# Smaller first segments in a rank-sorted segment reduction, with the id split in two parts

## The chip, the cores and the metric

The kernel runs on one core of a Trainium2 chip. The metric is the device time of one execution in microseconds; the time given for a kernel is the median over several runs.

## The reference

400,000 edges with 32 features each belong to 12,500 nodes (`src` is the node of an edge, in no order that helps). For each node the edges' features are summed, their maximum and mean are taken, and a two-layer network is applied and added to the input. The layer norm `h` in the source is not used by the result.

```python
row = edge_index[0]
seg_sum = jax.ops.segment_sum(edge_attr, row, num_segments=N)
seg_max = jax.ops.segment_max(edge_attr, row, num_segments=N)
cnt = jax.ops.segment_sum(jnp.ones((edge_attr.shape[0], 1)), row, num_segments=N)
seg_mean = seg_sum / jnp.maximum(cnt, 1.0)
seg_max = jnp.where(cnt > 0, seg_max, 0.0)
h = jnp.concatenate([seg_sum, seg_max, seg_mean, u[batch]], axis=1)
return x + (jax.nn.relu(h @ W1 + b1) @ W2 + b2)
```

## The kernel before, in words

**Tiles and chunks.** The 3125 tiles of 128 edges (one per partition) form 125 chunks of 25 tiles; a chunk is five groups of five tiles. An id is split into an owner (the partition, 0 to 127) and a block (0 to 97): lines 712 to 719 on VectorE (DVE) and line 607 on ScalarE, for all 3125 columns at once, before anything else needs them.

**Ranks and scatter.** For each edge the kernel finds its rank, the number of earlier edges of the same node in the same segment. One-hot rows (`make_hot`, L731) go through matmuls on TensorE (L464, L477, L480, L504, L508, L510), ScalarE copies intermediate results (L622, L630, L643, L645), and DVE picks the rank (L740) and makes the row number `rank x 12544 + node` (L747, L752, `make_positions`). GpSimd (POOL) then sends each tile's 128 edges with one indirect DMA (L443) to those rows of `sorted_rows` in HBM. A plane is the set of rows of one rank, 1568 KB. The position buffer of a group is free again when the scatters of that group in the chunk before have landed (`edges_sent`), so positions can be at most four groups ahead of the scatters.

**Segments.** `SEGMENTS` (line 18) lists (chunks, ranks, parts). Ranks are counted anew in each segment, and each segment has planes of its own, `ranks + 1` of them. When a segment is complete, its planes are read back in windows (`load_half`, L323) and folded, beside the ranks of a later segment: a pair of windows of `ranks / parts` planes per chunk, TensorE summing (L535), DVE masking and raising (L789, L794), taking the maximum over planes (L811, `take_ranks`) and adding the sums (L837). The fold begins LEAD = 3 chunks after the segment's end (SP_LEAD = 1 for the loads) and takes 7 chunks per part. The last segment is folded after all scatters, and the two-layer network follows on it.

**Zero fills.** Planes must be zero before scatters go to them. SyncE (SP) issues the fills (L313): all planes of segment 0 first, then the edge loads of chunk 0, then from chunk 1 on six fills per chunk, between the edge loads (L317), through 17 chunks. POOL waits for counts of them at the starts of segments 0, 1, 2 and 3 (lines 427 to 433).

**Order.** Each engine runs the same walk over segments and chunks (`run_chunks`), with loops that are unrolled by the number of parts; an engine works strictly in the order of its own program. The waits between engines are semaphores.

```python
SEGMENTS = [(4, 8, 1), (13, 14, 1), (57, 36, 3), (24, 18, 2), (17, 15, 1), (10, 12, 1)]
...
                    if s == 0:
                        pool.wait_ge(first_filled, q * (ranks[0] * 16) + ranks[0] * 16)
                    if s == 1:
                        pool.wait_ge(early_filled, q * (EARLY * 16) + EARLY * 16)
```

Of the kernel before, what the change touches and what calls it, by code (L numbers as in the profile page):

```python
# [17 lines left out]
SEGMENTS = [(4, 8, 1), (13, 14, 1), (57, 36, 3), (24, 18, 2), (17, 15, 1), (10, 12, 1)]  # L18
# [9 lines left out]
assert BASE[-1] <= PLANES  # L28


def build(nc, x, src, edge_attr, u, w1, b1, w2, b2, out, rows):
# [35 lines left out]
    for s in range(1, SEGS):  # L67
        assert SEGMENTS[s][0] >= LEAD + ROUNDS * parts[s - 1]

    assert first[1] == 4 and first[1] + 1 + ROUNDS * parts[0] <= 13 and first[2] == 17  # L70
# [12 lines left out]
    PAIRS = ROUNDS * sum(parts)  # L83
    last_steps = 1 + len(levels(depth[LAST]))
# [10 lines left out]
    with ctx:  # L95
# [46 lines left out]
        left_t = sb("left_t", [P, BLOCKS], FP32)  # L142
# [46 lines left out]
        owner_paired = sem("owner_paired")  # L189
        results_cleared = sem("results_cleared")  # L190
# [90 lines left out]
        def pair_at(s, q, r, j):  # L281

            return (s, q * PAIRS + (r * parts[s] + (pair_base[s] + j)), r * 2, j * depth[s],
                    q * STEPS + (r * (parts[s] * pair_steps[s]) + (step_base[s] + j * pair_steps[s])))

        def run_chunks(eng, q, lead, chunk):
# [21 lines left out]
        def _(sp):  # L308
# [27 lines left out]
            with sp.Fori(0, end) as q:  # L336
# [9 lines left out]
                def chunk(c, at, n, s, pair):  # L346
                    done = early_filled if s == 0 else \
                        middle_filled if s == 1 and (n is not None or pair is not None) else \
                        late_filled if s == 1 or (s == 2 and (n is not None and n < (FILL_CHUNKS + 1) * GROUPS)) else None
                    if n == 0:  # L350
                        done = None
                    for k in range(GROUPS):
                        if n != 0:
                            sp.wait_ge(edges_sent[k], c * (16 * GROUP))
                        load_group(c, at, k)
                        if done is not None:
                            fill(at * FILLS + (BASE[1] - FILLS + k), done)
                            if k == GROUPS - 1:
                                fill(at * FILLS + (BASE[1] - 1), done)
                        if pair is not None and k in (2, 4):  # L360
                            of, p, f, r, _ = pair
# [46 lines left out]
        def _(pool):  # L408
# [42 lines left out]
        def _(pe):  # L451
# [5 lines left out]
            with pe.Fori(0, end) as q:  # L457
# [27 lines left out]
                def turn_counts(s):  # L485
                    if s > 0:
                        pe.wait_ge(sum_folded, q * (PAIRS * 2) + (pair_base[s] * 2 + 2))
                    nc.tensor.transpose(count_ps, seg_count[:, :], ident_f[0:BLOCKS, 0:BLOCKS])\
                        .then_inc(count_turned, 1)
# [38 lines left out]
                def sum_ranks(pair, h, a, z):  # L528
                    s, p, _, _, _ = pair
                    if a == 0:  # L530
                        pe.wait_ge(win_loaded[h], p * 16 + 16)
                        pe.wait_ge(left_step, q * (3 * SEGS) + (3 * s + 3))
                        pe.wait_ge(sum_folded, p * 2 + (h + 2))
# [70 lines left out]
        def _(act):  # L604
            end = end_register(act, "act_end")
            act.wait_ge(split_done, 3)
            nc.scalar.activation(owner_2[:, :, :], owner.unsqueeze(2).to_broadcast([P, TILES, 2]), ACT.Copy)\
                .then_inc(owner_paired, 1)

            with act.Fori(0, end) as q:  # L610
# [41 lines left out]
                run_chunks(act, q, LEAD, chunk)  # L652
# [45 lines left out]
        def _(dve):  # L698
            end = end_register(dve, "dve_end")
            nc.vector.memset(x_sb[P - 32:P, :], 0.0).then_inc(x_cleared, 1)  # L700
# [11 lines left out]
            nc.vector.tensor_copy(src_f[:, :], src_i).then_inc(split_done, 1)  # L712
            dve.wait_ge(split_done, 1)
            nc.vector.tensor_scalar(src_i, src_f[:, :], -(BLOCKS - 1) / 2, 1.0 / BLOCKS, ALU.add, ALU.mult)\
                .then_inc(split_done, 1)
            dve.wait_ge(split_done, 2)
            nc.vector.tensor_copy(owner, src_i).then_inc(split_done, 1)
            dve.wait_ge(split_done, 3)
            nc.vector.scalar_tensor_tensor(block_2[:, :, :], owner.unsqueeze(2).to_broadcast([P, TILES, 2]),
                                           -float(BLOCKS),  # L720
                                           src_f[:, :].unsqueeze(2).to_broadcast([P, TILES, 2]),
                                           ALU.mult, ALU.add).then_inc(split_done, 1)
            dve.wait_ge(const_cast, 4)
            dve.wait_ge(split_done, 4)
            dve.wait_ge(owner_paired, 1)

            with dve.Fori(0, end) as q:
# [28 lines left out]
                def take_counts(s):  # L756
                    done = q * (3 * SEGS) + 3 * s
                    dve.wait_ge(count_turned, q * SEGS + (s + 1))
                    nc.vector.tensor_scalar(left_t[:, :], count_ps, -float(BASE[s]), None, ALU.add).then_inc(left_step, 1)
                    dve.wait_ge(left_step, done + 1)  # L760
                    nc.vector.tensor_tensor(left_sum[:, :], left_sum[:, :], left_t[:, :], ALU.add)
                    nc.vector.reduce_max(most_s[:, :], left_t[:, :], axis=AXIS_X).then_inc(left_step, 1)
# [23 lines left out]
                def raise_part(s, h, col, r, a, z, steps):  # L786
# [3 lines left out]
                                            left_t[:, bass.ds(col, SLOTS)].unsqueeze(1).to_broadcast([P, z - a, SLOTS]),  # L790
# [48 lines left out]
                def chunk(c, at, n, s, pair):  # L839
                    for g in range(GROUPS):  # L840
                        if pair is not None and g in (2, 4):
                            _, p, f, _, _ = pair
# [5 lines left out]
                        of, p, f, r, steps = pair  # L848
# [15 lines left out]
                dve.wait_ge(results_cleared, 1)  # L864
                run_chunks(dve, q, LEAD, chunk)
# [45 lines left out]
                def raise_last(f):  # L911
# [8 lines left out]
                    nc.vector.tensor_tensor(mask, left_t[:, f * SLOTS:(f + 1) * SLOTS].unsqueeze(1)  # L920
# [44 lines left out]
```

## Time and profile before

| what | value |
|---|---|
| median of 3 runs | 4190.97 us (4185.63 to 4190.98) |
| the profiled execution's own time | 4180.1 us |
| its span, first to last instruction | 4178.3 us |
| POOL busy | 3038.9 us (73%) |
| TensorE busy | 2923.4 us (70%) |
| DVE busy | 2473.6 us (59%) |
| ScalarE busy | 1833.3 us (44%) |
| mean granted TensorE clock | 0.692 of full speed |

The profile shows one execution. Its page lists busy times, the chain of work that ended last and the costliest groups of instructions; the trace behind it lists single instructions in order of time (start, duration, engine, line, output and inputs, and in brackets the idle time before it with what ended that), waits, and DMA issues with their time to landing.

### The profile page before, as it was taken

The numbers are of one execution on the slowest core, as the hardware profiler recorded it, in microseconds if no ns is written. First come the engines' busy times: TensorE is split into PE (matmuls) and PEld (weight loads), VectorE is DVE, ScalarE is ACT, GpSimd is POOL, SyncE is SP. The second block draws the span as 40 slices with busy tenths as digits, with TensorE's granted clock in tenths as the row PEclk, the third lists the DMA queues.
The fourth block names the chain that finished last, engine by engine and source line by source line (L and its number), as shares of the span: only waits on it lengthen the run. The fifth ranks groups of instructions, "written<-read, shape, count | busy, mean of one in ns | idle before, by whom it ended". The sixth has DMA issues, their size and how long they took to land.

```text
span 4178.3 us, 86445 instructions
## 1 busy us (share of the span) xinstructions
PE 2923.4 (70%) x19960; PEld 2194.7 (53%) x19960; DVE 2473.6 (59%) x10140; ACT 1833.3 (44%) x5899; POOL 3038.9 (73%) x3143
## 2 busy tenths in 40 slices
PE   5677668876666666666666677777876777767857
PEld 3455446654444444444444456666654565546635
DVE  5466438863333333333333368888875777748867
ACT  4444444454444444444444444444444444444435
POOL 5777777777777777777777777777777777777740
PEclk7578558875555555555555578888886888759868
DMA  7899974411111111111111143443322333224334
GB/s 296 332 380 377 345 281 119 119 26 26 26 26 25 26 25 26 25 26 26 26 26 26 49 114 106 119 119 107 105 80 67 94 86 95 65 62 135 113 91 134
DMA packets 410044, 454.49 MB, mean 109 GB/s; under 512 B 65002, under 2 KB 381460, under 8 KB 409620
## 3 DMA queue, kind: packets, MB, share of 16 engines
q1 hardware_dynamic: 309876, 401.37, 29.3%
q0 software_dynamic: 100000, 51.40, 5.1%
q14 instruction: 127, 1.04, 0.1%
q8 instruction: 41, 0.67, 0.1%
HBM read 221.50 MB, written 231.02 MB: 108 GB/s over the span
## 4 chain that ended last, share of the span: by engine, by line
POOL 47%; issue 22%; DVE 12%; PE 9%; DMA 6%; POOLq 1%; ACT 1%; DVEq 1%; SPq 1%; ACTq 0%
POOL sorted_rows L443 47%; DVE peak_ps L811 4%; DMA sorted_rows<-edges,position 3%; DMA edges<-in_edge_attr 2%; PE misc_ps L535 2%; DVE raised L794 2%; PE start_ps L504 2%; DVE picked L740 1%; PE place_ps L508 1%; DVE hot_owner L731 1%; PE same_ps L477 1%; PE place_ps L510 1%; DVE raised L823 1%; DMA sorted_rows<-zeros 1%; PE same_ps L480 1%
## 5 line engine op out<-in xcount | busy, mean ns | idle before, releaser
L443 POOL DMA_INDIRECT sorted_rows<-edges,position x3125 | 3030.1, 970 | 984.3 <-issue 969.6
L508 PE MATMUL place_ps<-start_sb,lent 98*128 98x128 bf16 x3125 | 853.9, 273 | 979.8 <-DVE rank_f L740 979.3
L622 ACT ACTIVATE start_sb<-start_ps 98x128 bf16<-98x128 f32 x3125 | 867.5, 278 | 1196.9 <-PE place_ps L510 574.6
L740 DVE CUSTOM_DVE_ANT_0 picked<-place_ps,hot_owner 128x128 bf16<-128x128 f32 x3125 | 864.0, 289 | 399.5 <-PE place_ps L510 346.1
L504 PE MATMUL start_ps<-hot_owner,hot_block 128*98 128x128 bf16 x3125 | 939.8, 301 | 181.7 <-ACT start_sb L622 136.9
L508 PEld LDWEIGHTS place_ps<-start_sb,lent 98*128 98x128 bf16 x3125 | 389.2, 125 | 1077.3 <-DVE rank_f L740 1060.1
L510 PE MATMUL place_ps<-hot_owner,lent 128*128 128x128 bf16 x3125 | 867.6, 278 | 0.0
L504 PEld LDWEIGHTS start_ps<-hot_owner,hot_block 128*98 128x98 bf16 x3125 | 468.1, 150 | 757.7 <-ACT start_sb L622 638.2
L752 DVE SCALAR_TENSOR_TENSOR position<-rank_c,src_f 128x5 int32<-128x5 f32 x625 | 103.7, 166 | 1188.8 <-DMA sorted_rows<-edges,position 1149.3
L480 PE MATMUL same_ps<-lent 98*128 98x128 bf16 x3125 | 699.2, 282 | 0.0
L643 ACT ACTIVATE lent<-hot_t_ps 98x256 bf16<-98x256 bf16 x625 | 239.6, 383 | 1027.9 <-PE hot_t_ps L464 1024.2
L464 PE MATMUL hot_t_ps<-ident_b,hot_block 128*98 128x128 bf16 x3125 | 616.8, 272 | 24.2 <-DVE hot_owner L731 23.2
L535 PE MATMUL misc_ps<-win,ident_f 128*128 128x224 f32 x2548 | 633.1, 406 | 0.0
L535 PEld LDWEIGHTS misc_ps<-win,ident_f 128*128 128x128 f32 x2548 | 550.3, 225 | 17.1
L630 ACT ACTIVATE lent<-same_ps 128x512 bf16<-128x512 f32 x1250 | 541.8, 434 | 0.3
L477 PE MATMUL same_ps<-later_b,ident_b 128*128 128x512 bf16 x1250 | 513.4, 411 | 0.0
L464 PEld LDWEIGHTS hot_t_ps<-ident_b,hot_block 128*98 128x98 bf16 x3125 | 410.5, 167 | 35.1 <-DVE hot_owner L731 24.4
L480 PEld LDWEIGHTS same_ps<-lent 98*128 98x128 bf16 x3125 | 385.5, 132 | 0.8 <-issue 0.8
L510 PEld LDWEIGHTS place_ps<-hot_owner,lent 128*128 128x128 bf16 x3125 | 385.0, 123 | 0.0
L811 DVE TENSOR_TENSOR peak_ps<-raised,peak_ps 128x448 f32<-128x448 f32 x525 | 329.8, 628 | 16.2
L794 DVE SCALAR_TENSOR_TENSOR raised<-peak_ps,win 128x896 f32<-128x896 f32 (+2 forms) x224 | 332.6, 1485 | 7.7
L731 DVE TENSOR_TENSOR hot_owner<-owner,iota_b 128x640 bf16<-128x640 bf16 x625 | 304.7, 488 | 0.0
(82 smaller groups left out, 1732.1 us busy)
## 6 DMA issues: line engine op xcount, KB each, us to landing
sorted_rows<-zeros SPq DMA_DIRECT2D x110, 1568.0 KB, 17.4
win<-sorted_rows SPq DMA_DIRECT2D x56, 1344.0 KB
edges<-in_edge_attr SPq DMA_DIRECT2D x625, 80.0 KB
sorted_rows<-edges,position POOLq DMA_INDIRECT x3125
win<-sorted_rows SPq DMA_DIRECT2D x28, 1008.0 KB
win<-sorted_rows SPq DMA_DIRECT2D x14, 1680.0 KB
win<-sorted_rows SPq DMA_DIRECT2D x14, 1568.0 KB
win<-sorted_rows SPq DMA_DIRECT2D x14, 896.0 KB
```

The costliest lines, as they stand in the source:

```text
L443: nc.gpsimd.indirect_dma_start(out=rows[:, :], out_offset=bass.IndirectOffsetOnAxis(ap=position[:, t:t + 1], axis=0), in_=edges[:, k, j * ...
L464: last = nc.tensor.transpose(hot_t_ps[0:BLOCKS, j * P:(j + 1) * P], hot_block[:, slot * GROUP + j, :], ident_b[:, :])
L477: nc.tensor.matmul(same_ps[:, a * P:z * P].rearrange("p (j m) -> p j m", m=P), ident_b[:, :], later_b[:, :].unsqueeze(1).to_broadcast([P, ...
L480: last = nc.tensor.matmul(same_ps[:, j * P:(j + 1) * P], hot, hot, start=False, stop=j in (BANK_TILES - 1, GROUP - 1), skip_group_check=True)
L504: nc.tensor.matmul(start_ps[0:BLOCKS, 0:P], hot_block[:, t, :], hot_owner[:, t, :], start=False, stop=False, skip_group_check=True).then_i ...
L508: nc.tensor.matmul(place_slot(j), hot_block_t[:, slot, j * P:(j + 1) * P], start_sb[:, j, :], start=True, stop=False)
L510: nc.tensor.matmul(place_slot(j), earlier[:, slot, j * P:(j + 1) * P], hot_owner[:, t, :], start=False, stop=True).then_inc(place_ready, 1)
L535: last = nc.tensor.matmul(side_sums[h], ident_f[:, :], win[:, h, r, :], start=(r == 0), stop=(r == depth[s] - 1))
L622: nc.scalar.activation(start_sb[:, j, :], start_ps[0:BLOCKS, 0:P], ACT.Copy)\
L630: nc.scalar.activation(earlier[:, slot, a * P:z * P], same_ps[:, a * P:z * P], ACT.Relu)\
L740: nc.vector.tensor_tensor_reduce(out=picked[:, j, :], in0=place_slot(j), in1=hot_owner[:, t, :], scale=1.0, scalar=0.0, op0=ALU.mult, op1= ...
L811: nc.vector.tensor_tensor(peak, raised[:, :, r, :], prior, ALU.max).then_inc(unit_step, 1)
```

## The change

The first two segments become (2 chunks, 6 ranks) and (7, 10) instead of (4, 8) and (13, 14); the third becomes (65, 39, 3) instead of (57, 36, 3), so that it ends at chunk 74 as before, with 13 planes per window instead of 12. Both first segments are folded beside the third (`BESIDE`): segment 0 in chunks 12 to 18, segment 1 in chunks 19 to 25. Segment 2 is folded beside segment 3 in chunks 77 to 97, as before. `left_t` gets a second buffer. SP fills 6 planes first instead of 8, and issues six more fills directly behind the edge loads of chunk 0; in later chunks two fills follow the first edge load and one each of the others. The ids are split for the first 50 columns (`HEAD`, two chunks) at the start; the rest is split behind chunk 1 (`split_rest` on DVE, `pair_rest` on ScalarE). POOL clears `run_sum` and `run_max` behind the split of the head, and clears `x_sb`, which DVE did.

```diff
-SEGMENTS = [(4, 8, 1), (13, 14, 1), (57, 36, 3), (24, 18, 2), (17, 15, 1), (10, 12, 1)]
+SEGMENTS = [(2, 6, 1), (7, 10, 1), (65, 39, 3), (24, 18, 2), (17, 15, 1), (10, 12, 1)]
+
+BESIDE = [[], [], [0, 1], [2], [3], [4]]
...
+    HEAD = SEGMENTS[0][0] * CHUNK
...
-    EARLY, MIDDLE, REMAIN = 3 * FILLS, 8 * FILLS, 6 * FILLS
+    EARLY, MIDDLE, REMAIN = 2 * FILLS, 7 * FILLS, 8 * FILLS
...
-                ahead = lead if s > 0 else 1
+                ahead = lead if BESIDE[s] else 1
...
-                if s > 0:
-                    k = parts[s - 1]
+                for of in BESIDE[s]:
+                    k = parts[of]
                     with eng.Fori(0, ROUNDS) as r:
                         for j in range(k):
-                            chunk(q * CHUNKS + (r * k + (a + j)), r * k + (a + j), None, s, pair_at(s - 1, q, r, j))
+                            chunk(q * CHUNKS + (r * k + (a + j)), r * k + (a + j), None, s, pair_at(of, s, q, r, j))
                     a += ROUNDS * k
                 if z > a:
                     with eng.Fori(a, z) as c:
                         chunk(q * CHUNKS + c, c, None, s, None)
+                if s == 0 and behind_first is not None:
+                    behind_first()
...
                         load_group(c, at, k)
-                        if done is not None:
-                            fill(at * FILLS + (BASE[1] - FILLS + k), done)
-                            if k == GROUPS - 1:
-                                fill(at * FILLS + (BASE[1] - 1), done)
+                        for i in range(k, FILLS, GROUPS):
+                            if done is not None and n != 0:
+                                fill(at * FILLS + (BASE[1] + i), done)
...
+                    if n == 0:
+                        for i in range(FILLS):
+                            fill(BASE[1] + i, done)
...
+            pool.wait_ge(split_done, 4)
             nc.gpsimd.memset(run_sum[:, :, :], 0.0)
             nc.gpsimd.memset(run_max[:, :, :], -FLT_MAX).then_inc(results_cleared, 1)
+            pool.wait_ge(results_cleared, 1)
+            nc.gpsimd.memset(x_sb[P - 32:P, :], 0.0).then_inc(x_cleared, 1)
...
+                def pair_rest():
+                    act.wait_ge(rest_split, q * 3 + 2)
+                    nc.scalar.activation(owner_2[:, HEAD:, :], owner[:, HEAD:].unsqueeze(2)
+                                         .to_broadcast([P, TILES - HEAD, 2]), ACT.Copy).then_inc(rest_paired, 1)
...
+                def split_rest():
+
+                    nc.vector.tensor_scalar(src_i[:, HEAD:], src_f[:, HEAD:], -(BLOCKS - 1) / 2, 1.0 / BLOCKS,
+                                            ALU.add, ALU.mult).then_inc(rest_split, 1)
+                    dve.wait_ge(rest_split, q * 3 + 1)
+                    nc.vector.tensor_copy(owner[:, HEAD:], src_i[:, HEAD:]).then_inc(rest_split, 1)
+                    dve.wait_ge(rest_split, q * 3 + 2)
+                    nc.vector.scalar_tensor_tensor(block_2[:, HEAD:, :],
+                                                   owner[:, HEAD:].unsqueeze(2).to_broadcast([P, TILES - HEAD, 2]),
+                                                   -float(BLOCKS),
+                                                   src_f[:, HEAD:].unsqueeze(2).to_broadcast([P, TILES - HEAD, 2]),
+                                                   ALU.mult, ALU.add).then_inc(rest_split, 1)
+                    dve.wait_ge(rest_split, q * 3 + 3)
+                    dve.wait_ge(rest_paired, q + 1)
+                    dve.wait_ge(results_cleared, 1)
+
+                run_chunks(dve, q, LEAD, chunk, split_rest)
```

DVE's start before: the id split (`src_f`, `win`, `raised`, `block`) for all columns, then the first one-hot rows.

```order
L712 CAST src_f<-win 128x3125
L714 TENSOR_SCALAR win<-src_f 128x3125
L717 CAST raised<-win 128x3125
L719 SCALAR_TENSOR_TENSOR block<-raised,src_f 128x6250
L727 UNCONDITIONAL_BRANCH
L862 MEMSET left_sum 128x98
L863 MEMSET most_p 128x1
L731 TENSOR_TENSOR hot_block<-block,iota_b 128x490
L731 TENSOR_TENSOR hot_owner<-owner,iota_b 128x640
```

The same place after the change:

```order
L727 CAST src_f<-win 128x50
L729 TENSOR_SCALAR win<-src_f 128x50
L732 CAST raised<-win 128x50
L734 SCALAR_TENSOR_TENSOR block<-raised,src_f 128x100
L738 CAST src_f<-win 128x3075
L743 UNCONDITIONAL_BRANCH
L878 MEMSET left_sum 128x98
L879 MEMSET most_p 128x1
L747 TENSOR_TENSOR hot_block<-block,iota_b 128x490
L747 TENSOR_TENSOR hot_owner<-owner,iota_b 128x640
```

Four instructions over all columns have become four over 50 columns (100 for the pairs) and one conversion of the rest.

DVE at the end of segment 0's loop before (the last row of the loop's position, the loop's end, and the next chunk's first picks):

```order
L747 TENSOR_SCALAR rank_c<-rank_f 128x5
L749 REGISTER_ALU
L751 REGISTER_ALU
L752 ISA
L752 SCALAR_TENSOR_TENSOR position<-rank_c,src_f 128x5
L302 REGISTER_ALU
L302 COMPARE_AND_BRANCH
L739 ISA
L740 ISA picked,rank_f<-place_ps,hot_owner 128x128
```

The same place after the change; the position is that of chunk 1's first group:

```order
L768 SCALAR_TENSOR_TENSOR position<-rank_c,src_f 128x5
L309 REGISTER_ALU
L309 COMPARE_AND_BRANCH
L882 TENSOR_SCALAR win<-src_f 128x3075
L884 ISA
L885 CAST raised<-win 128x3075
L886 REGISTER_ALU
L887 SCALAR_TENSOR_TENSOR block<-raised,src_f 128x6150
L892 REGISTER_ALU
L893 REGISTER_ALU
L755 ISA
L756 ISA picked,rank_f<-place_ps,hot_owner 128x128
```

Three instructions over 3075 columns, with their waits, now stand between two groups of the walk.

SP's start before (`sorted_rows<-zeros` is a fill, `edges<-in_edge_attr` an edge load):

```order
L313 DMA sorted_rows<-zeros 256x1x1568 x8
L317 DMA edges<-in_edge_attr 128x160 x5
L302 UNCONDITIONAL_BRANCH
L302 ISA
L317 ISA
L317 DMA edges<-in_edge_attr 128x160
L313 ISA
L313 DMA sorted_rows<-zeros 256x1x1568
```

And after the change:

```order
L322 DMA sorted_rows<-zeros 256x1x1568 x6
L326 DMA edges<-in_edge_attr 128x160 x5
L322 DMA sorted_rows<-zeros 256x1x1568 x6
L309 UNCONDITIONAL_BRANCH
L360 ISA
L326 DMA edges<-in_edge_attr 128x160
L322 DMA sorted_rows<-zeros 256x1x1568 x2
L326 DMA edges<-in_edge_attr 128x160
```

Two fills fewer stand ahead of the first edge loads, and six more between them and chunk 1's first.

## Rows read from the trace of the kernel before

**Rows 1.** The page: the chain that ended last, by engine, and one costly group.

```profile
POOL 47%; issue 22%; DVE 12%; PE 9%; DMA 6%; POOLq 1%; ACT 1%; DVEq 1%; SPq 1%; ACTq 0%
...
L535 PE MATMUL misc_ps<-win,ident_f 128*128 128x224 f32 x2548 | 633.1, 406 | 0.0
```

**Rows 2.** View of line L443: durations min/median/max in ns; idle before, us, times.

```profile
L443 POOL DMA_INDIRECT sorted_rows<-edges,position x3125: 954/958/7069, 41.4 to 4023.0; - x196
...
  issue: 969.6, 3077
```

**Rows 3.** POOL in order of time: start us, duration us, what, [idle before].

```profile
6.87 2.71 POOL L422 MEMSET run_max<- 128x3136 f32 x1
41.36 1.14 POOL L443 DMA_INDIRECT sorted_rows<-edges,position  x1 [31.78 <-issue]
...
3062.16 0.96 POOL L443 DMA_INDIRECT sorted_rows<-edges,position  x1 [0.31 <-issue]
...
4022.97 0.96 POOL L443 DMA_INDIRECT sorted_rows<-edges,position  x1 [0.30 <-issue]
```

**Rows 4.** The chain that ended last, in order of time: sixth and eighth fill.

```profile
10.14 1.42 SPq L313
...
13.78 26.21 DMA sorted_rows<-zeros
```

**Rows 5.** DMA issues from 10.1 to 11.5 us: count, size, time to landing.

```profile
sorted_rows<-zeros SPq DMA_DIRECT2D x1, 1568.0 KB, 21.3
```

**Rows 6.** DVE in order of time, the first 33 us.

```profile
7.43 2.23 DVE L702 CAST iota_b<-iota_i 128x128 bf16<-128x128 int32 x1
...
11.69 1.79 DVE L714 TENSOR_SCALAR win<-src_f 128x3125 int32<-128x3125 f32 x1
...
15.34 6.67 DVE L719 SCALAR_TENSOR_TENSOR block<-raised,src_f 128x6250 bf16<-128x6250 f32 x1
...
22.39 0.41 DVE L731 TENSOR_TENSOR hot_block<-block,iota_b 128x490 bf16<-128x490 bf16 x1
...
32.43 0.17 DVE L752 SCALAR_TENSOR_TENSOR position<-rank_c,src_f 128x5 int32<-128x5 f32 x1
```

**Rows 7.** POOL and DVE in order of time, near 3762 and near 4002 us.

```profile
3761.61 0.63 DVE L811 TENSOR_TENSOR peak_ps<-raised 128x448 f32<-128x448 f32 x1
3761.68 1.39 POOL L443 DMA_INDIRECT sorted_rows<-edges,position  x1 [0.31 <-issue]
...
4001.28 6.67 DVE L891 TENSOR_TENSOR x_sb<-x_sb,b_sb 128x6272 f32<-128x6272 f32 x1
4001.72 7.07 POOL L443 DMA_INDIRECT sorted_rows<-edges,position  x1 [0.30 <-issue]
```

**Rows 8.** Busy time by window: scatters L443 (their count), then positions L752.

```profile
0.00:3062.10 3062.10, 2296.68 (x2375) 0.66 0.35 115
...
0.00:3047.70 3047.70, 78.75 (x475) 0.65 0.35 115
```

**Rows 9.** DVE in order of time: positions of chunks 20, 26, 80, 95, 118, 124.

```profile
659.71 0.17 DVE L752 SCALAR_TENSOR_TENSOR position<-rank_c,src_f 128x5 int32<-128x5 f32 x1 [0.23 <-DVE rank_c L747]
...
864.43 0.17 DVE L752 SCALAR_TENSOR_TENSOR position<-rank_c,src_f 128x5 int32<-128x5 f32 x1 [0.23 <-DVE rank_c L747]
...
2566.11 0.17 DVE L752 SCALAR_TENSOR_TENSOR position<-rank_c,src_f 128x5 int32<-128x5 f32 x1 [0.23 <-DVE rank_c L747]
...
3047.86 0.17 DVE L752 SCALAR_TENSOR_TENSOR position<-rank_c,src_f 128x5 int32<-128x5 f32 x1 [0.23 <-DVE rank_c L747]
...
3777.00 0.17 DVE L752 SCALAR_TENSOR_TENSOR position<-rank_c,src_f 128x5 int32<-128x5 f32 x1 [0.23 <-DVE rank_c L747]
...
3981.96 0.17 DVE L752 SCALAR_TENSOR_TENSOR position<-rank_c,src_f 128x5 int32<-128x5 f32 x1 [0.23 <-DVE rank_c L747]
```

**Rows 10.** Groups of instructions of line L794, by shape: busy us, mean ns.

```profile
L794 DVE SCALAR_TENSOR_TENSOR raised<-peak_ps,win 128x1344 f32<-128x1344 f32 x84 | 130.8, 1558 | 2.9
L794 DVE SCALAR_TENSOR_TENSOR raised<-peak_ps,win 128x1568 f32<-128x1568 f32 x42 | 75.2, 1792 | 1.4
```

More of the change, by code:

```diff
@@ L67, in build @@
     for s in range(1, SEGS):
-        assert SEGMENTS[s][0] >= LEAD + ROUNDS * parts[s - 1]
-    assert first[1] == 4 and first[1] + 1 + ROUNDS * parts[0] <= 13 and first[2] == 17
+        assert SEGMENTS[s][0] >= LEAD + ROUNDS * sum(parts[j] for j in BESIDE[s])
+    assert first[1] == 2 and first[2] == 9 and SP_LEAD + ROUNDS * parts[0] == 8
+    assert BASE[2] - 1 <= BASE[1] + EARLY and BASE[3] - 1 <= BASE[1] + EARLY + MIDDLE
     DEPTH = max(depth)
@@ L83, in build @@
     PAIRS = ROUNDS * sum(parts)
+    pairs_before = [ROUNDS * sum(parts[j] for k in range(s + 1) for j in BESIDE[k]) for s in range(SEGS)]
     last_steps = 1 + len(levels(depth[LAST]))
@@ L189, in build @@
         owner_paired = sem("owner_paired")
+        rest_split = sem("rest_split")
+        rest_paired = sem("rest_paired")
         results_cleared = sem("results_cleared")
@@ L346, in chunk @@
                 def chunk(c, at, n, s, pair):
[L347 to L351, printed above, removed]
+                    done = early_filled if s == 0 else middle_filled if s == 1 else \
+                        late_filled if s == 2 and (n is not None or (pair is not None and pair[0] == 0)) else None
                     for k in range(GROUPS):
@@ L699, in _ @@
             end = end_register(dve, "dve_end")
-            nc.vector.memset(x_sb[P - 32:P, :], 0.0).then_inc(x_cleared, 1)
             dve.wait_ge(const_made, 6)
@@ L711, in _ @@
             dve.wait_ge(src_loaded, 16)
-            nc.vector.tensor_copy(src_f[:, :], src_i).then_inc(split_done, 1)
+            nc.vector.tensor_copy(src_f[:, 0:HEAD], src_i[:, 0:HEAD]).then_inc(split_done, 1)
             dve.wait_ge(split_done, 1)
-            nc.vector.tensor_scalar(src_i, src_f[:, :], -(BLOCKS - 1) / 2, 1.0 / BLOCKS, ALU.add, ALU.mult)\
+            nc.vector.tensor_scalar(src_i[:, 0:HEAD], src_f[:, 0:HEAD], -(BLOCKS - 1) / 2, 1.0 / BLOCKS, ALU.add, ALU.mult)\
                 .then_inc(split_done, 1)
             dve.wait_ge(split_done, 2)
-            nc.vector.tensor_copy(owner, src_i).then_inc(split_done, 1)
+            nc.vector.tensor_copy(owner[:, 0:HEAD], src_i[:, 0:HEAD]).then_inc(split_done, 1)
             dve.wait_ge(split_done, 3)
-            nc.vector.scalar_tensor_tensor(block_2[:, :, :], owner.unsqueeze(2).to_broadcast([P, TILES, 2]),
+            nc.vector.scalar_tensor_tensor(block_2[:, 0:HEAD, :], owner[:, 0:HEAD].unsqueeze(2).to_broadcast([P, HEAD, 2]),
                                            -float(BLOCKS),
-                                           src_f[:, :].unsqueeze(2).to_broadcast([P, TILES, 2]),
+                                           src_f[:, 0:HEAD].unsqueeze(2).to_broadcast([P, HEAD, 2]),
                                            ALU.mult, ALU.add).then_inc(split_done, 1)
+            nc.vector.tensor_copy(src_f[:, HEAD:], src_i[:, HEAD:]).then_inc(split_done, 1)
             dve.wait_ge(const_cast, 4)
-            dve.wait_ge(split_done, 4)
+            dve.wait_ge(split_done, 5)
             dve.wait_ge(owner_paired, 1)
@@ L758, in take_counts @@
                     dve.wait_ge(count_turned, q * SEGS + (s + 1))
-                    nc.vector.tensor_scalar(left_t[:, :], count_ps, -float(BASE[s]), None, ALU.add).then_inc(left_step, 1)
+                    nc.vector.tensor_scalar(left_t[:, s % 2, :], count_ps, -float(BASE[s]), None, ALU.add).then_inc(left_step, 1)
                     dve.wait_ge(left_step, done + 1)
-                    nc.vector.tensor_tensor(left_sum[:, :], left_sum[:, :], left_t[:, :], ALU.add)
-                    nc.vector.reduce_max(most_s[:, :], left_t[:, :], axis=AXIS_X).then_inc(left_step, 1)
+                    nc.vector.tensor_tensor(left_sum[:, :], left_sum[:, :], left_t[:, s % 2, :], ALU.add)
+                    nc.vector.reduce_max(most_s[:, :], left_t[:, s % 2, :], axis=AXIS_X).then_inc(left_step, 1)
                     dve.wait_ge(left_step, done + 2)
@@ L919, in raise_last @@
                     mask = last_masks[h].rearrange("p (r b) -> p r b", b=SLOTS)
-                    nc.vector.tensor_tensor(mask, left_t[:, f * SLOTS:(f + 1) * SLOTS].unsqueeze(1)
+                    nc.vector.tensor_tensor(mask, left_t[:, LAST % 2, f * SLOTS:(f + 1) * SLOTS].unsqueeze(1)
                                             .to_broadcast([P, depth[LAST], SLOTS]),
```

34 lines of the change are left out of this document (16 added, 18 removed).

## The prediction

> **What bounds the kernel now.** I read the page first, then GpSimd's (POOL's) scatter line, POOL in order of time, the positions that VectorE (DVE) hands to POOL, and last the start-up. The page puts 47% of the chain that ended last on the scatter L443 and 22% on "issue" [rows 1]. The line's own view shows why: 3125 scatters with a median of 958 ns [rows 2]; the first starts at 41.36 us, after 31.78 us of idle time, and the last at 4022.97 [rows 3]. That is (4022.97 - 41.36) / 3124 = 1.2745 us from one scatter to the next, 31.86 us per chunk of 25. Of the idle time 969.6 us in 3077 pieces stands as "issue": less the opening 31.78 it is 0.30 each, the step from one scatter to the next. So from 41.36 to 4022.97 POOL waits for nobody, and the time is the first scatter's start, plus 3125 scatters, plus the 154 us after the last (4178.3 - 4023.9), in which the change touches nothing. A part of the change counts only if it moves the first scatter, lengthens scatters, or makes POOL wait.
>
> **The first scatter.** It waits for the zero fills of segment 0's planes. The eighth fill is issued at 13.78 and takes 26.21 [rows 4], so it lands at 39.99; the first scatter follows 1.37 later. The sixth is issued at 10.14 [rows 4] and lands 21.3 later [rows 5], at 31.44. With six fills the scatter starts at 31.44 + 1.37 = 32.8: **-8.5 us**. What could be late next is the first position, ready at 32.60 before [rows 6], 10.2 after the first one-hot row at 22.39. The id split ahead of it (9.88 to 22.3) shrinks to 50 columns and one copy. Against that, POOL's three memsets now run behind the head split: 2.71 each for run_max [rows 3] and run_sum of the same width, and x_sb, twice as wide, some 5.4: 10.8 in all. The cast at 7.43 took 2.23 us and ended with POOL's run_max memset at 9.58 [rows 3, 6], so such memsets can hold DVE. If they held it throughout: 9.88 + 0.5 + 10.8 + 10.2 = 31.4, just level with the fills. I charge 0, at most 1.
>
> **The rest of the split, now among the scatters.** Three DVE instructions: tensor_scalar and cast at 1.79 x 3075/3125 = 1.76 each (the row of L714; L717 is alike) and the block_2 operation at 6.67 x 6150/6250 = 6.56 [rows 6]. They stand behind chunk 1's first position, which needs the first five scatters done: they begin some 8 us after the first scatter, while POOL is in chunk 0. As a delay of positions they cost nothing: chunk 1's second group is scattered 30 x 1.27 = 38 us after the first scatter, and the split is over by about 20. But POOL itself is held. When DVE adds b2 to x_sb for 6.67 us (two inputs in SBUF), the scatter that starts in it takes 7.07 instead of 0.96; behind a DVE maximum of 0.63 with two SBUF inputs it takes 1.39 [rows 7]. block_2 also has two SBUF inputs. The next scatter asks some 1.2 us after the last got through, so block_2 costs 6.56 - 1.2 = 5.4; the first short operation costs on average 1.76 - 1.27/2 = 1.1, and the second 0.7 (the next scatter asks 1.2 us after the first operation ends, and waits for the rest of the second). Sum **+7.2**; bounds 0 (no hold) and 10.1 (all three in full). I stay near the upper rows, since the 7.07 row is nearest in kind and length.
>
> The Trainium skill (SBUF — State Buffer, section Who interferes with whom) says copies, casts and tensor_scalar in a two-port mode lock GpSimd out whole, but that a two-input tensor_tensor contends only with GpSimd's reads, and that in a probe it did not stall DMA issue. By that the block_2 term would be 0 and the sum 5.4 lower; the 7.07 row differs from that probe, perhaps because a scatter reads its positions, and the row decides.
>
> **Fills in another order.** 102 fills as before, but chunk 0 now issues six right behind its edge loads, and two stand ahead of chunk 1's second edge load. One fill takes (39.99 - 31.44) / 2 = 4.27. Chunk 1's second group of edges lies behind eight: 31.4 + 8 x 4.27 = 65.6, with the small transfers about 69; POOL needs it at 32.8 + 38 = 71, and 78 with the hold above. The twelve fills that open segment 1 end near 31.4 + 12 x 4.27 + 4 = 87; needed at 32.8 + 50 x 1.27 = 96. Cost 0, covered by 2 to 9 us; without that cover some us.
>
> **Folds of segments 0 and 1.** Depth 6 and 10 replace 8 and 14, at other chunks. POOL never waited there, so nothing is gained.
>
> **Fold of segment 2, 13 ranks a part instead of 12**, beside segment 3 (chunks 77 to 97, the same as before). Positions come early; how early is the cover. 2375 scatters stand before 3062.10 and 475 positions before 3047.70 [rows 8], so the position of 3047.86 [rows 9] is that of the scatter at 3062.16 [rows 3], chunk 95's first group: ready at 3048.03, 14.1 us ahead. With 12 ranks positions come every (3047.86 - 2566.11) / 15 = 32.1 us a chunk, hardly slower than POOL; with 14 ranks (chunks 20 to 26) every (864.43 - 659.71) / 6 = 34.1; with 15 (chunks 118 to 124) every (3981.96 - 3777.00) / 6 = 34.2 [rows 9]. So the pace here is set by the fold. One rank more: two raises grow from 1344 to 1568 elements, 2 x (1.792 - 1.558) = 0.47 [rows 10], and one maximum more, 0.63 and its gap of 0.03 [rows 7]: 1.13 us a chunk. Over the 18 chunks 77 to 94 that is 20.3, against a cover of 14.1: POOL waits **+6.2** near 3060. Bounds per rank: 0.68 from the 15-rank stretch (no wait) and 1.94 if two fold matmuls of 0.406 [rows 1] come on top (20.8). I take DVE's own work, which lies between, close to the 1.0 of the 14-rank stretch.
>
> **Sum.** -8.5 + 7.2 + 6.2 = +4.9 on the profiled execution's 4180.1. That execution lies 10.9 below the median of the runs, 4190.97, so I put the change on the median: **4195.9, say 4196**. A measurement tells about 0.2% (8.4 us) from no change; this is within it.
>
> **Rivals.**
> - *The fold eats more than the cover* (slower). Place: the last turns of segment 2's fold. With 1.6 us per rank the wait is 18 x 1.6 - 14.1 = 14.7 and the time 4190.97 - 8.5 + 7.2 + 14.7 = 4204. From 1.32 per rank on it is slower than the bound. For it: the 14.1 us left, and PE gets two matmuls more per chunk as well. Against: the 15-rank stretch, at 0.68.
> - *The fold keeps within the cover*, under 0.78 per rank: 4190.97 - 8.5 + 7.2 = 4190. For it the 15-rank stretch, against it DVE's 1.13.
> - *block_2 holds no scatter*: only the short operations cost, 1.8 together: 4190.97 - 8.5 + 1.8 + 6.2 = 4190.5. The 7.07 row speaks against it; by the rule of the Trainium skill quoted above this is what would come. With the rival above as well: 4184.
> - *The start is not earlier*, because positions or edges come late: about 4204. Little speaks for it beyond the thin covers of 1 and 2 us.
>
> **Chances.** The forecast 0.45; deep fold 0.28; fold within cover 0.13; block_2 free 0.10; no earlier start 0.04. Deep fold, no earlier start and the upper edge of the forecast give slower 0.34; the two gains together, or their lower edges, faster 0.08; within 0.2% 0.58. The range goes from 4184 (both gains) to 4209 (per rank 1.85, toward the bound).
>
> **What would show it.** Right: first scatter near 32.8; within 10 to 20 us of it one scatter of some 6 us and one or two of 1.5 to 2.7; no idle time over 0.31 at the starts of segments 1 and 2; idle time before scatters around 3050 to 3130, some 6 us together, ended by DVE positions; 154 us after the last scatter. Wrong: a first scatter still near 41, no long scatter beside block_2, a wait of POOL on fills near 70 to 100, or no wait near 3060.

## The result, and the profile after

| | before | after |
|---|---|---|
| median | 4190.98 us (6 runs, 4185.63 to 4193.4) | 4205.91 us (6 runs, 4196.44 to 4208.31) |
| profiled execution, its own time | 4180.1 us | 4196.44 us |
| its span | 4178.3 us | 4194.3 us |

The ratio is 1.0032, 95% interval 1.0022 to 1.0042: **slower by some 13 us** (the medians lie 14.9 apart), more than the 0.2% that the prediction took as the least difference. The forecast was 4196 and no difference; the time lies in the range (4184 to 4209), beside the rival "the fold eats more than the cover" (4204). Two executions far above all others, one of before (6133 us) and one of the early split below (4301 us), are in the medians and counts below, not in the ratios.

The page of after: the chain that ended last, by engine, and the scatter's group (busy us, mean ns, idle before). In the chain, [rows 1] had POOL at 47%:

```profile
POOL 50%; issue 22%; DVE 11%; PE 8%; DMA 6%; POOLq 1%; ACT 1%; DVEq 1%; SPq 0%; ACTq 0%
...
L454 POOL DMA_INDIRECT sorted_rows<-edges,position x3125 | 3039.7, 973 | 979.7 <-issue 951.3
```

So POOL still bounds it, and the account is kept by POOL: its start, its long scatters, its waits, and the tail behind the last scatter.

**Start.** The chain of after in order of time (start, duration), then POOL and DVE of after in order of time:

```profile
10.47 22.29 DMA sorted_rows<-zeros
```

```profile
8.70 4.26 POOL L430 MEMSET run_sum<- 128x3136 f32 x1 [4.42 <-DVE block L734]
12.91 2.71 POOL L431 MEMSET run_max<- 128x3136 f32 x1
15.68 5.32 POOL L433 MEMSET x_sb<- 32x6272 f32 x1
34.12 1.12 POOL L454 DMA_INDIRECT sorted_rows<-edges,position  x1 [13.13 <-issue]
```

```profile
10.70 0.41 DVE L747 TENSOR_TENSOR hot_block<-block,iota_b 128x490 bf16<-128x490 bf16 x1
...
21.06 0.17 DVE L768 SCALAR_TENSOR_TENSOR position<-rank_c,src_f 128x5 int32<-128x5 f32 x1
```

The sixth fill lands at 32.76 and the first scatter follows 1.36 later, 7.24 us earlier than at 41.36 [rows 3]. The first position is ready at 21.23: the memsets did not hold DVE throughout.

**The split among the scatters.** DVE, then POOL of after in order of time:

```profile
47.05 1.76 DVE L882 TENSOR_SCALAR win<-src_f 128x3075 int32<-128x3075 f32 x1
48.85 1.76 DVE L885 CAST raised<-win 128x3075 f32<-128x3075 int32 x1
50.65 6.57 DVE L887 SCALAR_TENSOR_TENSOR block<-raised,src_f 128x6150 bf16<-128x6150 f32 x1
```

```profile
46.90 2.03 POOL L454 DMA_INDIRECT sorted_rows<-edges,position  x1 [0.30 <-issue]
49.24 2.21 POOL L454 DMA_INDIRECT sorted_rows<-edges,position  x1 [0.30 <-issue]
51.75 6.30 POOL L454 DMA_INDIRECT sorted_rows<-edges,position  x1 [0.30 <-issue]
58.35 0.96 POOL L454 DMA_INDIRECT sorted_rows<-edges,position  x1 [0.30 <-issue]
```

Three scatters are long by 1.07, 1.25 and 5.34 over 0.96: 7.66 us. At the starts of segments 1 and 2 POOL waits for nothing.

**The waits of the fold.** What POOL waited for in the whole execution of after (us in total, times, longest):

```profile
POOL sorted_rows L454 <- DMA edges<-in_edge_attr: 19.0, 23, 3.2
```

Between 2859 and 3110 us eleven scatters start 0.63 to 3.24 us after the end of the one before; less the usual step of 0.31 each that is 13.9 us. Two of them, in POOL's order of time:

```profile
2859.07 0.95 POOL L454 DMA_INDIRECT sorted_rows<-edges,position  x1 [0.31 <-issue]
2862.68 0.96 POOL L454 DMA_INDIRECT sorted_rows<-edges,position  x1 [2.66 <-DMA edges<-in_edge_attr]
...
2958.75 1.00 POOL L454 DMA_INDIRECT sorted_rows<-edges,position  x1 [0.30 <-issue]
2962.97 0.95 POOL L454 DMA_INDIRECT sorted_rows<-edges,position  x1 [3.23 <-DMA edges<-in_edge_attr]
```

Seven of the eleven, 12.0 us, are ended by an edge load and none by a position; for the other four the trace names nothing. SP's issues just before the second, in order of time, and what all DMA queues moved from 2930 to 2970 (one number per us):

```profile
2955.07 0.38 SPq L332 DMA_DIRECT2D win<-sorted_rows  x1
2955.65 1.44 SPq L326 DMA_DIRECT2D edges<-in_edge_attr  x2
```

```profile
GB/s 0 16 16 37 140 350 380 349 351 224 13 16 24 17 0 16 16 16 15 1 16 16 16 6 10 16 79 330 378 365 338 231 0 0 16 16 8 16 16 17
```

The window load, which SP lets go only when the fold has freed the window, stands ahead of two edge loads; 2956 to 2962 belong to it, and the scatter starts at 2962.97. SP's own waits ahead of window loads are ended by TensorE's sum of the window before (15 waits from 2859 to 3110, 207.5 us).

**The pace behind it.** Positions of the first groups, in chunks 77 and 86 of before, then in chunks 77, 86 and 95 of after:

```profile
2466.75 0.17 DVE L752 SCALAR_TENSOR_TENSOR position<-rank_c,src_f 128x5 int32<-128x5 f32 x1 [1.83 <-DMA sorted_rows<-edges,position]
...
2758.19 0.17 DVE L752 SCALAR_TENSOR_TENSOR position<-rank_c,src_f 128x5 int32<-128x5 f32 x1 [0.23 <-DVE rank_c L747]
```

```profile
2470.82 0.17 DVE L768 SCALAR_TENSOR_TENSOR position<-rank_c,src_f 128x5 int32<-128x5 f32 x1 [0.23 <-DVE rank_c L763]
...
2773.72 0.17 DVE L768 SCALAR_TENSOR_TENSOR position<-rank_c,src_f 128x5 int32<-128x5 f32 x1 [0.23 <-DVE rank_c L763]
...
3075.10 0.17 DVE L768 SCALAR_TENSOR_TENSOR position<-rank_c,src_f 128x5 int32<-128x5 f32 x1 [0.23 <-DVE rank_c L763]
```

Chunk 95 of before stands at 3047.86 [rows 9]. From 77 to 95 that is 604.28 us in after against 581.11: 33.57 us a chunk instead of 32.28, **1.29 us more with one rank more** in this pair of executions. Busy time in the nine chunks 77 to 85, of before and then of after (window, length, busy us and instructions of PE, PEld, DVE, ACT, POOL, mean granted clock, DMA share, GB/s):

```profile
2466.75:2758.19 291.44, 226.03 (x1641) 183.97 (x1641) 241.25 (x828) 124.22 (x403) 221.94 (x229) 0.86 0.39 112
```

```profile
2470.82:2773.72 302.90, 240.21 (x1685) 196.09 (x1683) 252.10 (x837) 124.52 (x406) 230.33 (x239) 0.84 0.39 115
```

The stretch grows by 11.46 us and DVE's busy time by 10.85; TensorE's grows too, by 14.2. The lead of the first group, from the end of its position to its first scatter, falls from 19.5 (chunk 77) over 9.3 (83) and 3.2 (86) to 1.9 (88), and stays between 1.5 and 2.9; before it was 15.8 in chunk 86.

**The tail.** The last scatter starts at 4039.49 instead of 4022.97; behind its end lie 153.9 us, 154.4 before.

**The account of the two executions:** -7.2 (start) + 7.7 (split) + 13.9 (waits) = 14.4 of 16.3. The other 2 us are scatters lengthened elsewhere. Two executions of nearly one program differ by more: in the last experiment (below), the kernel before without its 7.07 us scatter, all scatters took 3030.0 us in sum against 3030.1 with it, so some 6 us more fell on others. These 2 us are given no cause.

### The profile page after: what moved, and what is told of

Its sections match the earlier page's. It is cut to its first block, busy times and chain, and to the rows that moved or that the text cites. A ratio compares the mean times of both kernels' runs of the same rounds, so it can differ in the third digit from the quotient of the medians.

```text
span 4194.3 us, 86235 instructions
## 1 busy us (share of the span) xinstructions
PE 2921.7 (70%) x19876; PEld 2189.4 (52%) x19876; DVE 2443.6 (58%) x10122; ACT 1831.2 (44%) x5900; POOL 3055.5 (73%) x3144
## 4 chain that ended last, share of the span: by engine, by line
POOL 50%; issue 22%; DVE 11%; PE 8%; DMA 6%; POOLq 1%; ACT 1%; DVEq 1%; SPq 0%; ACTq 0%
POOL sorted_rows L454 50%; DVE peak_ps L827 4%; DMA sorted_rows<-edges,position 3%; PE misc_ps L546 2%; DMA edges<-in_edge_attr 2%; DVE raised L810 2%; PE start_ps L515 1%; DVE picked L756 1%; PE place_ps L519 1%; DVE hot_owner L747 1%; DVE raised L839 1%; PE same_ps L488 1%; PE place_ps L521 1%; DMA sorted_rows<-zeros 1%; ACT start_sb L633 1%
## 5 line engine op out<-in xcount | busy, mean ns | idle before, releaser
L475 PE MATMUL hot_t_ps<-ident_b,hot_block 128*98 128x128 bf16 x3125 | 619.3, 274 | 12.5 <-DVE hot_owner L747 11.6
L810 DVE SCALAR_TENSOR_TENSOR raised<-peak_ps,win 128x1344 f32<-128x1344 f32 (+4 forms) x224 | 322.8, 1441 | 7.7
L827 DVE TENSOR_TENSOR peak_ps<-raised,peak_ps 128x448 f32<-128x448 f32 x504 | 316.6, 628 | 15.5
```

The costliest lines, as they stand in the source:

```text
L475: last = nc.tensor.transpose(hot_t_ps[0:BLOCKS, j * P:(j + 1) * P], hot_block[:, slot * GROUP + j, :], ident_b[:, :])
L827: nc.vector.tensor_tensor(peak, raised[:, :, r, :], prior, ALU.max).then_inc(unit_step, 1)
```

## The experiments

Each ratio is to the kernel before, run on the same chip as the experiment. Its medians there were 4183.07 to 4184.44 us, against the 4190.98 of the table above, so ratios are compared and not times. In us a ratio is taken times 4187.

**One rank less in the fold.**

```diff
+    depth[2] = 12
...
```

> The changed kernel, but the fold of the third segment reads 12 planes per window instead of 13; planes 37 to 39 of that segment are left out of sums and maxima. Theory (the 13th plane makes the fold slower than the scatters and the cover runs out): the waits of POOL between 2859 and 3110 us, 13.9 us together, vanish, the lead of the positions stays above 12 us, and the time is 4206 - 14 = 4192. Rival (the waits come from the new order of edge loads and fills, or from the longer third segment, not from the plane): they stay, 4206.

Measured: 4189.09 us (11 runs), ratio 1.0014 [1.0005, 1.0022]: +6. What POOL waited for:

```profile
POOL sorted_rows L455 <- DMA edges<-in_edge_attr: 6.1, 20, 0.3
```

These are the usual steps of 0.3 us: no wait is left in the fold's stretch, and the lead never falls under some 13 us; the three held scatters remain (1.92, 2.21, 6.29). What follows: the waits come from the thirteenth rank, and go with it. By the ratios they cost 13.4 - 5.9 = 7.5 us, less than the 13.9 seen in one profile and forecast here; with intervals of 4 us each way the two do not clearly differ. Positions from chunk 77 to 95 took 585.02 us here, 32.50 a chunk. Against this kernel, which has the new first segments too, one rank costs 1.07 us a chunk and not 1.29.

**The old first segments with 13 ranks per part.**

```diff
-SEGMENTS = [(4, 8, 1), (13, 14, 1), (57, 36, 3), ...
+SEGMENTS = [(4, 8, 1), (13, 14, 1), (57, 39, 3), ...
...
+PLANES = max(PLANES, BASE[-1])
```

> The kernel before, with 39 ranks instead of 36 in the third segment, so 13 planes per window; nothing else of the change. Theory: the first scatter stays near 41.4 us, no scatter is held near 47 us, and POOL waits some 11 to 14 us between about 2850 and 3110: 4191 + 13 = 4204. Rival (the waits need the new head): 4191.

Measured: 4202.82 us (5 runs), ratio 1.0049 [1.0036, 1.0062]: +20. Its waits:

```profile
POOL sorted_rows L443 <- DMA edges<-in_edge_attr: 25.8, 28, 3.3
```

The first scatter is at 41.48 and none is held by a split, so the whole difference is the fold: 21.3 us of waits in 19 pieces from 2791 to 3113, nearly all in the same two groups of a chunk as in after. The forecast of 13 was too low: with the same fold, positions came every 33.88 us here and every 33.57 in after. The thirteenth rank alone is enough for a slower kernel. After has this fold with the new first segments, at 1.0032, so these show no loss.

**The rest of the split ahead of the scatters.** Chunk 1 is written out, and the rest of the split goes between chunk 0 and chunk 1.

```diff
+                if s == 0 and behind_first is not None:
+                    behind_first()
...
-                if z > a:
+                if s == 0:
+                    for c in range(a, z):
+                        chunk(q * CHUNKS + c, c, None, s, None)
+                elif z > a:
...
-                if s == 0 and behind_first is not None:
-                    behind_first()
```

> The changed kernel with the rest of the ids split directly behind chunk 0, before the first scatter, and chunk 1 outside a loop. Theory (DVE's three long instructions hold the scatters): the scatters of 2.03, 2.21 and 6.30 us become 0.96, 7.7 us less; the first scatter stays near 34.1; 4206 - 7.7 = 4198. Rival (these scatters are long because six fills fill the DMA queues then): they stay long, 4206. Second rival (the split now delays the first positions): first scatters late by some us, 4200 to 4206.

Measured: 4191.04 us (12 runs), ratio 1.0019 [1.001, 1.0028]: +8, 5.4 less than after where 7.7 was forecast; the two intervals overlap, so the rows carry this. DVE and POOL in order of time:

```profile
25.56 6.57 DVE L890 SCALAR_TENSOR_TENSOR block<-raised,src_f 128x6150 bf16<-128x6150 f32 x1
```

```profile
33.09 1.12 POOL L457 DMA_INDIRECT sorted_rows<-edges,position  x1 [12.09 <-DMA edges<-in_edge_attr]
34.52 1.28 POOL L457 DMA_INDIRECT sorted_rows<-edges,position  x1 [0.31 <-issue]
36.10 0.96 POOL L457 DMA_INDIRECT sorted_rows<-edges,position  x1 [0.30 <-DVE position L771]
```

block_2 is done at 32.13, before the first scatter, which starts no later for it; the three long scatters are gone. The waits of the fold stay (16.4 us). So the split's price was its place among the scatters; the six fills go out at the same times as in after, 21 to 33 us, and no scatter is long beside them.

**The early split, and a third segment of 57 chunks with 12 ranks per part; 32 chunks and 22 ranks in the fourth.**

```diff
-SEGMENTS = [(2, 6, 1), (7, 10, 1), (65, 39, 3), (24, 18, 2), ...
+SEGMENTS = [(2, 6, 1), (7, 10, 1), (57, 36, 3), (32, 22, 2), ...
```

> The kernel of the early split, with third and fourth segments (57, 36, 3) and (32, 22, 2) instead of (65, 39, 3) and (24, 18, 2). Theory: both costs are gone and the earlier start is kept: 4206 - 7.7 - 14 = 4184, 7 below the kernel before. Rival (11 planes per window in the fold of the fourth segment wear the lead down as 13 did): waits there, 4190 or more.

Measured: 4176.64 us (11 runs), ratio 0.9983 [0.9974, 0.9992]: **-7**. First scatter at 33.17, 8.2 us before that of the kernel before; no wait in any fold, also not in the fourth segment's with 11 planes per window; last scatter at 4016.87. With both costs taken away the earlier start comes through, as forecast. Against after that is 20.5 us by the ratios, while the two costs taken away singly gave 7.5 and 5.4; the intervals just allow the two to be equal, so that the parts add up rests on the rows of the profiles, the waits and the long scatters, and not on the ratios.

**The window load behind the edges of group 3.**

```diff
-                        if pair is not None and k in (2, 4):
+                        if pair is not None and k in (3, 4):
...
-                            h = k // 2 - 1
+                            h = k - 3
```

> The changed kernel, with the window load that stood ahead of the edges of group 3 moved one group back, so that these edges go ahead of it; nothing else. In the changed kernel POOL's waits between 2859 and 3110 us (13.9 us) stand at groups 3 and 0 and are ended by edge loads, the two groups whose edges stand behind a window load on SP. Theory (the pace of the fold sets the wait, the order on SP only decides which group shows it): the waits at group 3 go to group 0 and to the positions, 10 to 14 us stay, and the time is within 4 us of the changed kernel's, about 1.003 of the kernel before. Rival (the order on SP is the cause): the waits fall to under 4 us together and the ratio is about 1.000.

Measured: 4204.73 us (5 runs), ratio 1.005 [1.0036, 1.0063]. Its two longest waits:

```profile
2886.32 0.96 POOL L454 DMA_INDIRECT sorted_rows<-edges,position  x1 [4.02 <-DMA edges<-in_edge_attr]
...
3087.28 0.96 POOL L454 DMA_INDIRECT sorted_rows<-edges,position  x1 [3.32 <-DMA edges<-in_edge_attr]
```

All waits over 1 us are now at group 0; at groups 3 and 4 there is 0.5 to 0.7 left, and together it is 15.0 us beyond the usual steps. The order on SP chooses the group that waits; the pace of the fold sets how much. The rival (1.000) falls; the 1.003 that was forecast lies just under the interval.

**Which engine the thirteenth rank costs.** First TensorE sums only 12 planes of 13:

```diff
+                    summed = depth[s] - (s == 2)
-                    for r in range(a, z):
+                    for r in range(a, min(z, summed)):
...
```

> The changed kernel with one matmul less per window in the fold of segment 2: TensorE sums 12 of the 13 planes of each part (the sums of the planes 12, 25 and 38 are left out of the result), while DVE raises all 13 and takes their maximum, and the window loads are as long as before. It tells which engine the thirteenth rank's price of 1.27 us per chunk comes from. Theory (DVE sets the pace: two longer raises and one more maximum, 1.13 us): positions of chunks 77 to 86 still come every 33.4 to 33.7 us, POOL still waits 11 to 15 us, ratio about 1.003. Rival (the two matmuls of 0.41 us per chunk pay a large part): the positions come every 32.9 us or less and the waits fall to under 6 us.

Measured: 4204.71 us (4 runs), ratio 1.0047 [1.003, 1.0064]. The nine chunks 77 to 85:

```profile
2473.30:2775.80 302.50, 235.38 (x1650) 191.19 (x1648) 252.41 (x838) 125.01 (x406) 230.25 (x238) 0.83 0.39 115
```

```profile
POOL sorted_rows L454 <- DMA edges<-in_edge_attr: 22.9, 26, 3.2
```

TensorE has 4.8 us less to do than in after, and the stretch is as long (302.5 against 302.9); 19 us of waits stay, more than the 11 to 15 forecast. Then the thirteenth maximum cut to one column:

```diff
+                        cols = slice(0, 1 if s == 2 and r == depth[s] - 1 else COLS)
-                        nc.vector.tensor_tensor(peak, raised[:, :, r, :], prior, ALU.max).then_inc(unit_step, 1)
+                        nc.vector.tensor_tensor(peak[:, :, cols], raised[:, :, r, cols], prior[:, :, cols], ...
```

> The changed kernel with the thirteenth maximum of each window pair of segment 2 cut to one column of each half (the other columns of planes 12, 25 and 38 are left out of the maxima), while TensorE sums 13 planes and DVE raises 13. Theory (DVE sets the pace): some 0.55 us of the 0.63 go away in each chunk, positions of chunks 77 to 86 come every 33.0 to 33.2 us, and over 18 chunks that is 10 us of the 13.9 us of waits: 2 to 6 us are left, ratio about 1.001. Rival (another engine sets the pace): the positions come as in the changed kernel, every 33.6 us, and 11 to 15 us of waits stay.

Measured: 4188.08 us (10 runs), ratio 1.0011 [1.0001, 1.002]. The same nine chunks, and the waits:

```profile
2470.55:2763.32 292.77, 231.95 (x1686) 189.91 (x1684) 246.95 (x838) 124.89 (x406) 222.63 (x231) 0.87 0.41 119
```

```profile
POOL sorted_rows L454 <- DMA edges<-in_edge_attr: 6.1, 20, 0.3
```

DVE has 5.15 us less to do, 0.57 a chunk, and the stretch is 10.1 us shorter, 1.13 a chunk; no wait is left, though window loads are as long as in after. So DVE sets the pace, as the prediction had it. The nine chunks of the kernel with twelve planes agree:

```profile
2478.07:2772.15 294.08, 235.24 (x1650) 190.98 (x1648) 243.38 (x829) 125.09 (x406) 224.35 (x229) 0.84 0.38 110
```

TensorE is as busy there as with the sum of twelve (235.2 and 235.4 us), DVE 9.0 us less, and the stretch is 8.4 us shorter. The stretch less DVE's busy time is 50.2 us in before, 50.8 in after, 50.1 with the sum of twelve and 50.7 with twelve planes.

With the shortened maximum it is 45.8. That the stretch gives twice what DVE's work lost was not expected. The other half is DVE's waiting for TensorE's ranks, in after and then here:

```profile
DVE picked L756 <- PE place_ps L521: 23.0, 78, 0.5
```

```profile
DVE picked L756 <- PE place_ps L521: 17.8, 67, 0.5
```

The mean granted clock, between its levels of 1.2 and 2.4 GHz (0.5 and 1), was 0.87 in this execution and 0.84 in after, and TensorE was busy 8.3 us less with as many matmuls; whether that clock is the cause of the shorter waits or a companion these runs don't tell.

**The addition of b2 behind the last scatters**, first in the kernel of the shorter third segment, then alone in the kernel before. The same line is added to both:

```diff
+                dve.wait_ge(edges_sent[GROUPS - 1], q * (CHUNKS * 16 * GROUP) + CHUNKS * 16 * GROUP)
```

> The kernel of the shorter third segment with the early split, and on DVE a wait for the edges of the last scatters before b2 is added to x_sb, so that the 6.67 us addition no longer lies beside scatters. Theory (an operation of two SBUF inputs holds a scatter for its whole length): no scatter over 2 us near the end, the last scatter some 6 to 7 us earlier, at most 1 us given back behind it: 5 us less than the kernel it starts from, about 0.997 of the kernel before. Rival (the addition lies ahead of work that the tail waits for, and comes late by its own length): the last scatter earlier, but the stretch behind it longer by 5 to 7 us, and no gain.

Measured: 4166.43 us (5 runs), ratio 0.9961 [0.9947, 0.9974]: **-16**, the fastest of all, and by the ratios 9 us below the kernel that it starts from, where 5 was forecast.

> The kernel before with the same wait on DVE ahead of the addition of b2 to x_sb and nothing else. Theory: the scatter of 7.07 us at 4001.72 becomes 0.96, at most 1 us is given back in the stretch behind the last scatter, and the time falls by 5 us, ratio about 0.9988. Rival: the stretch behind the last scatter grows by as much and the ratio is 1.000.

Measured: 4177.52 us (11 runs), ratio 0.9984 [0.9975, 0.9993]: -7. The scatter's own view in the first and in the second (min/median/max ns, first and last start), where before had a maximum of 7069 [rows 2]:

```profile
L457 POOL DMA_INDIRECT sorted_rows<-edges,position x3125: 954/958/1627, 33.0 to 4007.7; - x196
```

```profile
L443 POOL DMA_INDIRECT sorted_rows<-edges,position x3125: 954/958/1390, 41.3 to 4022.9; - x196
```

The 7 us scatter is gone from both, and the stretch behind the last scatter is 155.2 and 153.9 us: nothing to 1 us is given back. In the second the last scatter of the profiled execution is still at 4022.9, since other scatters were longer in that execution; the gain stands on the 11 runs, not on that profile.

## Why the prediction was right and wrong

The range held, the forecast itself did not: no difference was forecast, some 13 us came, and the sum was 10 us under the median. That the time lies in the range is owed to its upper edge (4209), which was drawn for the rival. The terms, one by one:

- **First scatter**, -8.5 forecast: -7.24. The sixth fill landed 22.3 us after its issue, not 21.3, and was issued 0.3 later. The memsets beside DVE cost nothing, as charged: the first position was ready at 21.23. *Right.*
- **Split among the scatters**, +7.2 forecast: 7.66 in the profile, and taking it away gave 5.4 by the ratios. *Right in kind and size.* The Trainium skill (SBUF — State Buffer, section Who interferes with whom) reports a probe in which a two-input tensor_tensor did not stall DMA; by that the rival "block_2 holds no scatter" would have come. The 6.30 us scatter under L887 and the 7.07 us one under the addition, which both went when the operation was moved, say otherwise for these indirect scatters; for tensor_scalar and cast (2.03, 2.21) page and trace agree.
- **Fills in another order**, 0 forecast: 0, since POOL waits for nothing at the starts of segments 1 and 2.
- **Fold with 13 ranks**, +6.2 forecast: 13.9. *The mechanism was right* (the fold's pace through DVE, eating the cover until POOL waits); **the term was mis-sized in both halves.** The pace fell by 1.29 us a chunk, not 1.13: over 18 chunks 23.2 instead of 20.3 (+2.9). How much of that is the rank itself is open, since against the kernel with twelve planes it was 1.07. The cover was taken as the 14.1 us that positions were ahead at chunk 95, down to nothing; but POOL needs edges as well, and these came behind window loads that wait for the same fold, so the lead stayed at 1.7 us and was not used up (+1.7); at chunk 77 it was 0.3 shorter than before (+0.3). The scatters between were 1.3 us quicker than before, which only lengthens the waits, and the end was put at chunk 94, while chunks 95 and 96 wait 1.65 more. 6.2 + 2.9 + 1.7 + 0.3 + 1.3 + 1.65 = 14.05, the eleven waits and one of 0.1. The waits began at 2859, not near 3060, and edge loads, not positions, ended them: both marks that the prediction gave failed.
- **Which case came:** the rival on the slower side, "the fold eats more than the cover". Its condition, over 1.32 a rank, was not quite met in after's profile, which is of the fastest of its six executions; there it came with a smaller price and a thinner cover. The four other profiles with 13 planes per window and all of their maxima have 33.73 to 33.88 us a chunk, 1.45 to 1.59 more than before. The two matmuls a chunk that were named for it cost nothing: with them taken off, the stretch was as long. The chance of 0.34 for slower was low for a forecast only 3.5 us under the bound (4195.9 against 4199.4), where 0.1 us a rank more makes 1.8 us.
- **The sum:** +16.3 in the profiles against +4.9. Of the difference the fold is 7.7, the start 1.3, the split 0.5 and the unexplained 2 us most of the rest.

## What to carry to other kernels

A cover is counted to the first operand that comes late, not the one that was looked at: take the lead of every input that the bound engine waits for, and of what stands ahead of it in its queue. Where two engines run at nearly the same pace, a per-turn cost is multiplied by the length of the stretch: here 0.1 us a chunk made 1.8 us, and 0.2 us more would have turned the forecast into slower. And long vector operations beside an engine that issues indirect DMAs are best put where it has nothing to issue: here ahead of the first scatter or behind the last one, for some 5 and 7 us.

## What was not expected of the hardware

- The addition of b2 and the scatter beside it, DVE and POOL in order of time, in after and then in the kernel of the shorter third segment:

```profile
4016.54 6.67 DVE L922 TENSOR_TENSOR x_sb<-x_sb,b_sb 128x6272 f32<-128x6272 f32 x1
...
4016.98 7.07 POOL L454 DMA_INDIRECT sorted_rows<-edges,position  x1 [0.30 <-issue]
```

```profile
3993.48 7.93 POOL L457 DMA_INDIRECT sorted_rows<-edges,position  x1 [0.30 <-issue]
...
3993.90 6.67 DVE L925 TENSOR_TENSOR x_sb<-x_sb,b_sb 128x6272 f32<-128x6272 f32 x1
```

  A scatter that starts under one of these long DVE operations ends 0.83 to 0.84 us after that operation's end: here 4024.05 after 4023.21, and in the split 58.05 after 57.22 (L887) and 51.45 after 50.61 (L885, a cast). Its price is then the operation's end less the scatter's start less 0.12. One that is already under way is held too: the scatter that started 0.42 us before the second addition above ended 0.84 after it and paid 6.97, and one that started 0.15 us before L882 ended 0.12 after its end. Where in its course a scatter is held these rows don't settle.
- One maximum less on DVE (0.57 us of its work) made each chunk of the fold 1.13 us shorter; the other half is shorter waits of DVE for TensorE, and their cause is open.
- Once per turn of the fold's loop of three chunks an engine stands for some 3 us with nothing in the trace that it waits for: DVE in after, ScalarE in before. The first time of each in this fold:

```profile
2538.85 0.29 DVE L756 CUSTOM_DVE_ANT_0 picked<-place_ps,hot_owner 128x128 bf16<-128x128 f32 x1 [3.16 <-issue]
```

```profile
2532.60 0.28 ACT L622 ACTIVATE start_sb<-start_ps 98x128 bf16<-98x128 f32 x1 [3.52 <-issue]
```

  On DVE that is 1.1 us a chunk, as much as the thirteenth rank was forecast to cost. What it is no run here shows.
- Profiled executions differ in all scatters at once: the median scatter is 958 ns in after and 962 in the profiles of the twelve planes, the early split and the later window load, which over 3125 of them is 12.5 us. In each of these three the profiled execution was the longest of those in its ratio. So a term of 2 us can't be read from the difference of two profiles' sums, only from single rows.
